# A decoder layer on eight cores: two loads split into contraction halves, zero products moved, and all engine orders rewritten

### What is the reference?

```python
def attn(x, W_q, W_kv, W_o):                  # spectral attention
    qf  = l2norm(fft(heads(x @ W_q.T)));  kvf = cumsum(l2norm(fft(heads(x @ W_kv.T))), axis=1)
    return merge(ifft(qf * kvf).real) @ W_o.T
def xattn(x, ctx, wq, wk, wv, wo, wk_ctx, wv_ctx, q_norm_w, k_norm_w):
    q = rope(rms_norm(x @ wq, q_norm_w));  k = rope(rms_norm(x @ wk, k_norm_w))
    k = concat(rms_norm(ctx @ wk_ctx, k_norm_w), k);  v = concat(ctx @ wv_ctx, x @ wv)
    return softmax(q @ k.T / sqrt(128) + causal_mask) @ v @ wo
def ffn(x, w_gate, w_up, w_down):             # mx: block-quantised operands
    return mx_linear(silu(mx_linear(x, w_gate)) * mx_linear(x, w_up), w_down)
x = layernorm(x + attn(x));  x = layernorm(x + xattn(x, ctx));  x = layernorm(x + ffn(x))
```

### Which lines change?

x and w_kv are loaded as two transfers each, one for each half of the contraction, with a semaphore for each; the features job runs both output tiles on one half before the other. ident and rope_q no longer come ahead of ctx_t. The first warm job has 46 products, not 32, and the third (42 products) leaves the head, where it stood beside the first, for a place ahead of iq 0. All four lists are rewritten.

```diff
-WARM, WARM_BANK = (32, 44, 42), (7, 2, 2)
+WARM, WARM_BANK = (46, 44, 42), (7, 2, 2)
 PE_ORDER = [
-    ("warm", 0), ("warm", 2), ("features", 0), ("project", 0), ("project", 1), ("features", 1), ("project", 2), ("project", 3), ("combine_out", 0),
-    ("residual_in", 0), ("residual_in", 1), ("cumsum", 0), ("k_ctx", 0), ("k_ctx", 1), ("k_ctx", 2), ("spec_turn", 0), ("v_ctx", 0), ("k_ctx", 3),
+    ("warm", 0), ("features", 0), ("features", 1), ("project", 0), ("project", 1), ("combine_out", 0), ("project", 2), ("project", 3), ("k_ctx", 0),
+    ("k_ctx", 1), ("k_ctx", 2), ("cumsum", 0), ("k_ctx", 3), ("residual_in", 0), ("spec_turn", 0), ("residual_in", 1), ("v_ctx", 0), ("v_ctx", 1),
...
-    ("k_select", 1), ("v_seq", 1), ("scores", 1), ("products", 0), ("scores", 2), ("scores", 3), ("scores", 4), ("products", 1), ("products", 2),
-    ("scores", 5), ("scores", 6), ("scores", 7), ("scores", 8), ("q_turn", 1), ("products", 3), ("products", 4), ("products", 5), ("scores", 9),
+    ("v_seq", 1), ("scores", 1), ("q_turn", 1), ("products", 0), ("scores", 2), ("scores", 3), ("products", 1), ("scores", 4), ("products", 2),
...
-    ("heads", 4), ("warm", 1), ("down_turn", 0), ("xq", 0), ("gate", 0), ("down_turn", 1), ("residual", 0), ("iq", 0), ("iq", 1), ("iq", 2),
-    ("down", 0), ("iq", 3), ("down", 1), ("down", 2), ("down", 3),
+    ("heads", 1), ("products_b", 23), ("o_turn", 3), ("heads", 2), ("o_turn", 4), ("heads", 3), ("fold", 0), ("heads", 4), ("down_turn", 0),
+    ("warm", 1), ("xq", 0), ("gate", 0), ("residual", 0), ("down_turn", 1), ("warm", 2), ("iq", 0), ("iq", 1), ("iq", 2), ("down", 0), ("iq", 3),
+    ("down", 1), ("down", 2), ("down", 3),
 ]
 ACT_ORDER = [
-    ("features", 0), ("square", 0), ("square", 1), ("high", 0), ("root", 0), ("features", 1), ("root", 1), ("high", 1), ("square", 2), ("m_out", 0),
+    ("high", 0), ("features", 0), ("high", 1), ("features", 1), ("square", 0), ("m_out", 0), ("square", 1), ("square", 2), ("square", 3), ("high", 2),
...
-    ("mx_abs", 10), ("o_turn", 3), ("o_turn", 4), ("ln_root", 2), ("root_table", 2), ("mx_abs", 11), ("silu_table", 0), ("xq", 1), ("down_turn", 0),
-    ("silu", 0), ("root_table", 1), ("down_turn", 1), ("iq", 0), ("iq", 1), ("iq", 2), ("iq", 3), ("ln_root", 3),
+    ("o_turn", 2), ("mx_abs", 10), ("o_turn", 3), ("o_turn", 4), ("mx_abs", 11), ("ln_root", 2), ("silu_table", 0), ("xq", 1), ("silu", 0),
+    ("down_turn", 0), ("root_table", 2), ("down_turn", 1), ("iq", 0), ("iq", 1), ("iq", 2), ("iq", 3), ("ln_root", 3),
 ]
 DVE_ORDER = [
-    ("tables", 0), ("norm_sum", 0), ("norm_sum", 1), ("unit", 0), ("unit", 1), ("low", 1), ("norm_sum", 2), ("norm_sum", 3), ("unit", 2), ("unit", 3),
-    ("product", 0), ("low", 2), ("product", 1), ("mx_scale", 0), ("stats", 0), ("stats", 1), ("scale", 0), ("scale", 1), ("mx_add", 0),
+    ("low", 1), ("tables", 0), ("norm_sum", 0), ("norm_sum", 1), ("norm_sum", 2), ("unit", 0), ("unit", 1), ("low", 2), ("unit", 2), ("norm_sum", 3),
+    ("product", 0), ("mx_scale", 0), ("unit", 3), ("product", 1), ("stats", 0), ("mx_add", 0), ("scale", 0), ("key_bias", 0), ("stats", 1),
...
-    ("mx_round", 10), ("mx_clip", 4), ("mid_norm", 0), ("centre", 0), ("quant_x", 0), ("mx_add", 11), ("mx_round", 11), ("mx_clip", 5), ("gate", 0),
+    ("mx_round", 10), ("halves", 0), ("mx_add", 11), ("mx_round", 11), ("mid_norm", 0), ("centre", 0), ("quant_x", 0), ("mx_clip", 5), ("gate", 0),
     ("fin", 0),
 ]
 LOADS = [
-    "ident", "rope_q", "ctx_t", "wk_ctx", "idft", "w_ot", "cum", "wv_ctx", "mask", "ffn0", "ffn3", "ffn1", "fold", "wq", "rope_k", "ffn2", "wk", "ffn4", "ffn5", "wv", "wo",
+    "ctx_t", "idft", "wk_ctx", "w_ot", "rope_q", "ident", "wv_ctx", "cum", "ffn1", "ffn2", "mask", "ffn0", "wk", "ffn3", "wq", "fold", "ffn4", "wv", "rope_k", "wo", "ffn5",
 ]
...
-            load(xt_in[:], "xt")
+            for k in range(KD):
+                sp.dma_start(xt_in[:, k * L:(k + 1) * L], a["xt"][:, k * L:(k + 1) * L]).then_inc(S[("d_xt0", "d_xt1")[k]], 16)
...
-            act.dma_start(w_in[:, 0].rearrange("p k j -> p (k j)"), a["w_kv"]).then_inc(S["d_w_kv"], 16)
+            for k in range(KD):
+                act.dma_start(w_in[:, 0, k], a["w_kv"][:, k * D:(k + 1) * D]).then_inc(S[("d_w_kv0", "d_w_kv1")[k]], 16)
...
-                    pe.wait_ge(S["d_w_q" if i else "d_w_kv"], 16)
-                    pe.wait_ge(S["d_xt"], 16)
-                    for t in range(KD):
-                        for k in range(KD):
+                    for k in range(KD):
+                        pe.wait_ge(S["d_w_q" if i else ("d_w_kv0", "d_w_kv1")[k]], 16)
+                        pe.wait_ge(S[("d_xt0", "d_xt1")[k]], 16)
+                        for t in range(KD):
                             last = pe.matmul(ps[:, i, t * L:(t + 1) * L], w_in[:, i, k, t * P:(t + 1) * P], xt[:, k],
-                                             start=(k == 0), stop=(k == KD - 1))
+                                             start=(k == 0 and t == 0), stop=(k == KD - 1 and t == KD - 1))
```

More of the change, by code:

```diff
@@ L46 @@
 O_BANK, OT_BANK, WO_BANK, MAG_BANK = (6, 5), 2, 3, 7
-WARM, WARM_BANK = (32, 44, 42), (7, 2, 2)
+WARM, WARM_BANK = (46, 44, 42), (7, 2, 2)
 PE_ORDER = [
-    ("warm", 0), ("warm", 2), ("features", 0), ("project", 0), ("project", 1), ("features", 1), ("project", 2), ("project", 3), ("combine_out", 0),
-    ("residual_in", 0), ("residual_in", 1), ("cumsum", 0), ("k_ctx", 0), ("k_ctx", 1), ("k_ctx", 2), ("spec_turn", 0), ("v_ctx", 0), ("k_ctx", 3),
-    ("spec_turn", 1), ("attn_out", 0), ("attn_out", 1), ("v_ctx", 1), ("v_ctx", 2), ("x1_turn", 0), ("k_sums", 0), ("v_ctx", 3), ("x1_turn", 1),
-    ("q_project", 0), ("q_project", 1), ("k_seq", 0), ("k_seq", 1), ("k_select", 0), ("q_turn", 0), ("v_seq", 0), ("k_sums", 1), ("scores", 0),
-    ("k_select", 1), ("v_seq", 1), ("scores", 1), ("products", 0), ("scores", 2), ("scores", 3), ("scores", 4), ("products", 1), ("products", 2),
-    ("scores", 5), ("scores", 6), ("scores", 7), ("scores", 8), ("q_turn", 1), ("products", 3), ("products", 4), ("products", 5), ("scores", 9),
[L58 to L63, removed]
-    ("heads", 4), ("warm", 1), ("down_turn", 0), ("xq", 0), ("gate", 0), ("down_turn", 1), ("residual", 0), ("iq", 0), ("iq", 1), ("iq", 2),
-    ("down", 0), ("iq", 3), ("down", 1), ("down", 2), ("down", 3),
@@ new lines @@
+    ("warm", 0), ("features", 0), ("features", 1), ("project", 0), ("project", 1), ("combine_out", 0), ("project", 2), ("project", 3), ("k_ctx", 0),
+    ("k_ctx", 1), ("k_ctx", 2), ("cumsum", 0), ("k_ctx", 3), ("residual_in", 0), ("spec_turn", 0), ("residual_in", 1), ("v_ctx", 0), ("v_ctx", 1),
+    ("attn_out", 0), ("v_ctx", 2), ("spec_turn", 1), ("k_sums", 0), ("attn_out", 1), ("x1_turn", 0), ("v_ctx", 3), ("k_select", 0), ("x1_turn", 1),
+    ("q_project", 0), ("k_seq", 0), ("k_seq", 1), ("q_project", 1), ("k_sums", 1), ("q_turn", 0), ("v_seq", 0), ("scores", 0), ("k_select", 1),
@@ new lines @@
+    ("v_seq", 1), ("scores", 1), ("q_turn", 1), ("products", 0), ("scores", 2), ("scores", 3), ("products", 1), ("scores", 4), ("products", 2),
+    ("scores", 5), ("products", 3), ("scores", 6), ("scores", 7), ("scores", 8), ("products", 4), ("scores", 9), ("products", 5), ("products", 6),
+    ("scores", 10), ("products", 7), ("scores", 11), ("scores", 12), ("scores", 13), ("products", 8), ("products", 9), ("products", 10),
+    ("scores", 14), ("o_turn", 0), ("scores", 15), ("scores", 16), ("products", 11), ("products", 12), ("products", 13), ("scores", 17),
@@ new lines @@
+    ("scores", 18), ("scores", 19), ("scores", 20), ("scores", 21), ("products", 14), ("products", 15), ("products", 16), ("scores", 22),
+    ("o_turn", 1), ("products", 17), ("products", 18), ("products", 19), ("scores", 23), ("products", 20), ("products", 21), ("products_b", 18),
+    ("products", 22), ("products", 23), ("products_b", 19), ("products_b", 20), ("o_turn", 2), ("heads", 0), ("products_b", 21), ("products_b", 22),
+    ("heads", 1), ("products_b", 23), ("o_turn", 3), ("heads", 2), ("o_turn", 4), ("heads", 3), ("fold", 0), ("heads", 4), ("down_turn", 0),
@@ L66 @@
+    ("warm", 1), ("xq", 0), ("gate", 0), ("residual", 0), ("down_turn", 1), ("warm", 2), ("iq", 0), ("iq", 1), ("iq", 2), ("down", 0), ("iq", 3),
+    ("down", 1), ("down", 2), ("down", 3),
 ]
 ACT_ORDER = [
-    ("features", 0), ("square", 0), ("square", 1), ("high", 0), ("root", 0), ("features", 1), ("root", 1), ("high", 1), ("square", 2), ("m_out", 0),
-    ("square", 3), ("root", 2), ("root", 3), ("high", 2), ("k_ctx", 0), ("k_ctx", 1), ("spec_turn", 0), ("k_ctx", 2), ("v_ctx", 0), ("spec_turn", 1),
@@ L70 @@
[L70 to L73, removed]
@@ L74 @@
-    ("exp", 12), ("exp", 13), ("mx_abs", 6), ("o_turn", 0), ("exp", 14), ("exp", 15), ("exp", 16), ("mx_abs", 7), ("exp", 17), ("exp", 18),
-    ("mx_abs", 8), ("o_turn", 1), ("exp", 19), ("exp", 20), ("exp", 21), ("exp_table", 0), ("mx_abs", 9), ("exp", 22), ("exp", 23), ("o_turn", 2),
```

(34 more changed lines are left out.)

### What does the profiler show before the change?

The page is one execution under the profiler, slowest core; times in us unless marked ns, Lnnn a source line. Parts: engine busy times, 40 slices in busy tenths (PEclk is TensorE's granted clock), DMA queues, the critical chain, the costliest instruction groups (busy, mean ns, idle before and its releaser), DMA issues.

```text
span 91.7 us, 1678 instructions; the slowest of 8 cores (91.0 to 91.7 us)
## 1 busy us (share of the span) xinstructions
PE 81.9 (89%) x563; PEld 59.0 (64%) x563; DVE 64.7 (71%) x157; ACT 54.9 (60%) x124; POOL 30.9 (34%) x27
## 2 busy tenths in 40 slices
PE   5999688999999999999999999999999899348940
PEld 5999466854484342882568889999788469118410
DVE  0002358799958788999989899876997738959331
ACT  0500287639867467577996975968835257767310
POOL 2000027000069202655093049985780061070000
PEclk9999999999999999999999999999999999985555
DMA  1879999999999999983000000000000000000000
GB/s 6 218 223 264 250 287 272 318 370 311 339 306 326 332 302 334 357 314 157 7 0 0 0 7 0 0 0 0 0 0 0 0 7 0 0 0 0 0 0 29
DMA packets 3894, 12.24 MB, mean 133 GB/s; under 512 B 688, under 2 KB 1328, under 8 KB 3632
## 3 DMA queue, kind: packets, MB, share of 16 engines
q1 hardware_dynamic: 3456, 11.83, 41.4%
q10 hardware_dynamic: 432, 0.33, 1.4%
HBM read 12.09 MB, written 0.07 MB: 133 GB/s over the span
## 4 chain that ended last, share of the span: by engine, by line
PE 70%; issue 14%; POOL 5%; ACT 4%; DVE 2%; POOLq 2%; ACTq 0%
PE ps L705 11%; PE ps L871 9%; PE ps L851 9%; PE ps L714 8%; POOL mx_s L325 4%; PE ps L803 4%; PE ps L795 4%; PE ps L721 4%; PE ps L729 3%; PE ps L956 2%; POOLq L101 2%; PE ps L774 2%; PE ps L754 2%; PE ps L812 2%; PE ps L825 2%
## 5 line engine op out<-in xcount | busy, mean ns | idle before, releaser
L325 POOL TENSOR_TENSOR mx_s<-mx_q,mx_blocks 128x1024 bf16<-128x1024 bf16 x6 | 11.5, 1912 | 17.2 <-DVE mx_q L651 17.2
L318 POOL TENSOR_TENSOR ffn<-ffn,mx_blocks 128x1024 f32<-128x1024 f32 x6 | 11.5, 1914 | 16.5 <-DVE mx_blocks L634 16.4
L429 ACT ACTIVATE probs<-ps,small 128x256 f32<-128x256 f32 x24 | 12.6, 566 | 5.2 <-PE ps L851 4.6
L871 PE MATMUL ps<-values,probs 128*128 128x129 f32 x96 | 13.1, 278 | 0.1
L871 PEld LDWEIGHTS ps<-values,probs 128*128 128x128 f32 x96 | 12.1, 191 | 1.6 <-ACT probs L429 0.7
L714 PE MATMUL ps<-warm 128*128 128x128 bf16 x118 | 9.7, 261 | 1.1 <-DVE warm L466 1.1
L714 PEld LDWEIGHTS ps<-warm 128*128 128x128 bf16 x118 | 9.4, 121 | 1.4 <-DVE warm L466 1.1
L639 DVE SCALAR_TENSOR_TENSOR ffn<-ps,ffn 128x512 f32<-128x512 f32 x12 | 8.1, 676 | 2.1 <-ACT ps L458 2.1
L851 PE MATMUL ps<-wk_ctx,k_ctx_t 128*128 128x256 f32 x32 | 8.7, 386 | 0.0
L647 DVE SCALAR_TENSOR_TENSOR mx_q<-ps,ffn 128x512 bf16<-128x512 f32 x12 | 8.2, 680 | 0.2
L458 ACT ACTIVATE ps<-ffn 128x512 f32<-128x512 bf16 x12 | 7.2, 601 | 1.6 <-DVE mx_q L647 1.5
(11 more groups left out here) (154 smaller groups left out, 161.6 us busy)
## 6 DMA issues: line engine op xcount, KB each, us to landing
ffn<-in_ffn SPq DMA_DIRECT2D x6, 512.0 KB, 18.3
wq<-in_wq SPq DMA_DIRECT2D x1, 2048.0 KB, 20.3
wo<-in_wo SPq DMA_DIRECT2D x1, 2048.0 KB, 27.1
ctx_t<-in_ctx_t SPq DMA_DIRECT2D x1, 512.0 KB, 9.1
wk_ctx<-in_wk_ctx SPq DMA_DIRECT2D x1, 512.0 KB, 10.1
wv_ctx<-in_wv_ctx SPq DMA_DIRECT2D x1, 512.0 KB, 11.6
wk<-in_wk SPq DMA_DIRECT2D x1, 512.0 KB, 21.8
wv<-in_wv SPq DMA_DIRECT2D x1, 512.0 KB, 23.8
```

The lines of the kernel that those rows point to most:

```text
L318: pool.tensor_tensor(by_block(ffn[:, i]), by_block(ffn[:, i]), per_block(mx_blocks[:, 1, i]), ALU.mult)\
L325: pool.tensor_tensor(by_block(mx_s[:, i % 2]), by_block(mx_q[:, i % 2]), per_block(mx_blocks[:, 2, i]), ALU.mult)\
L429: act.activation(probs[:, i], ps[:, SBANKS[i % 3], 0:GW], ACT.Exp, bias=other_bias if kt == KT - 1 else shift, scale=k_rms[:, kt * NKV + g ...
L871: last = pe.matmul(ps[:, o_bank(g, r), r * VW:(r + 1) * VW], probs[:, i, r * P:(r + 1) * P], values[:, kt, g], start=(i % KT == 0 and r == ...
```

### What were the times without the change?

| what | value |
|---|---|
| time, median of 3 | 95.46 us |
| the profiled execution: its own time / span of its slowest core | 94.6 / 91.7 us |
| busy: PE, DVE, ACT, POOL | 89%, 71%, 60%, 34% |
| PE busy in 26 to 46 us / 46 to 64 us / 72 to 83 us | 20.00 of 20 / 17.91 of 18 / 7.47 of 11 us |
| w_kv, xt issued at, landed after | 0.74 us and 5.6 us; 0.74 us and 5.4 us |
| ctx_t issued at, landed after | 2.59 us, 9.1 us |
| first exp: line 429 on the chain, table load included / the exp itself | 1.28 us at 44.91 / 0.57 us at 46.20 |
| q_turn 1 on the chain (line 964) | 0.44 us at 51.66 |
| last product of heads 4 ends, stats of the middle norm begin | 75.43, 75.48 us |
| granted TensorE clock: to 81 us / 81 to 82 / from 82 us to the end | 1.00 / 0.99 / 0.50 |

### Did it help?

The kernel now needs 3.0% more time.

| what | before | after |
|---|---|---|
| time, median of the runs that are compared | 95.31 us (94.25 to 95.52) | 97.86 us (97.85, 97.86, 98.08) |
| ratio after/before, 95% interval | | 1.0298 [1.0200, 1.0395] |
| profiled execution: time / slowest span | 94.6 / 91.7 us | 97.85 / 95.7 us |
| spans of the eight cores | 91.0 to 91.7 us | 92.6 to 95.7 us |

The kernel became slower by 3%, where 1.4 us of gain were forecast. Executions in which one die ran behind the other (most of them at a granted clock of about 0.82 and over 102 us), or that took over 1.5% more than the kernel's fastest, are left out of the comparisons everywhere, which leaves only one or two runs for some experiments.

The account below looks back on a forecast made before the run. TensorE was taken to bound the kernel from about 15 to 72 us, a chain of small steps the tail. 95.5 - 0.4 - 0.4 - 1.0 + 0.3, with a little clock gained, was put at 94.1 us, range 93.0 to 95.9.

Parts of the forecast that it names:

- Head: From the first features to k_ctx: k_ctx starts near 16.0 us where the same work ended at 16.4, about 0.4 us gained.
- the strongest way to lose: TensorE at its low rate in the head and in the zeros before iq 0: about 96.8 us; slower at all, chance 0.23.
- the second group of zeros at the low rate: Zero products placed ahead of iq 0, if run at the low clock, would hold iq 0 up by 2 us.
- TensorE is never idle for long from about 15 to 72 us: Between those times TensorE bounds the kernel, so the change can save only where TensorE waits.
- middle: At the first exp: q_turn 1 (0.44 us) moves into TensorE's wait, 0.4 us gained.
- the rest even: Apart from q_turn 1 moving into the wait for the first exp, nothing gained or lost in that stretch.
- Tail: Gate starts 1.0 us sooner with mx_add 11 and mx_round 11 ahead of the norm, if VectorE keeps up.
- 0.3 us lost to warm 2: Zero products ahead of iq 0 take about 2.5 us at full clock and may hold it up by 0.3 us.
- a little clock gained: At the end, the clock, 0.50 from 82 us before, may stay up; allowed for in rounding to 94.1 us.

### Why was the prediction wrong?

The kernel was forecast at 94.1 us (93.0 to 95.9), a gain of 1.4 us, and measured 97.86 against 95.31, 3.0% slower [2.0, 4.0]. The cause lies ahead of q_project (the first products with wq), in two parts that fall on different cores, so that nearly every core loses by one of them.

**The main cause: mx_scale 0 (block scales of the feed-forward weights) was moved ahead of product 1 (second half of the spectral product) in VectorE's list.** On the slowest core VectorE stood 2.18 us waiting for a weight chunk of the feed-forward layer, which nothing needed yet, then spent 3 us on its scales, while product 1 waited behind it and then took 2 us longer beside the GpSimd pass that the scales set off; TensorE, which needed product 1, idled 3.71 us (none before) and then ran at a granted clock of 0.50 for some 3 us. The first q_project came at 38.37 us, at most 33.19 before. With that one exchange made in the kernel before and nothing else, one execution took 99.4 us against 94.6, slowest span 96.4 against 91.7.

**The second: fewer zero products, with a wait behind the features.** With 46 zeros, not 74, the features (the first products of the layer) were done by 9.3 to 10.6 us, but project 0 couldn't start before 11.3 to 13.3, and six of eight cores ran at 0.50 for about 3.4 us between 11 and 19 us. Taking mx_scale 0 back alone gave 96.5 and 97.45 us; with 74 zeros as well it gave 94.1 to 95.4 us, a ratio of 1.0006 [0.9953, 1.0060] to the kernel before, and in the execution that was profiled no core had the low clock there. Together the two make up the loss. The 74 zeros both end later and leave a shorter wait (0.4 to 1.9 us, 1.7 to 3.1 in the changed kernel); which of the two keeps the clock up was not separated. Shortening the wait ahead of project alone, with both copies of the features ahead of the split of ctx_t on ScalarE, gave 96.4 and 96.9 us: project 0 started at 8.9 to 10.1 us, but TensorE then idled ahead of k_ctx, and six cores still had 0.50. wq, which landed at 33.0 to 36.3 us (28.6 to 30.5 before), was hidden behind them: the changed kernel never waited for it, but with them gone single cores did, for up to 2.6 us.

Step by step:

- *"Head: about 0.4 us gained."* The work was placed rightly: ctx_t landed at 9.8 us on core 2 (estimated 10.3) and project 0 started at 11.84 there (forecast 12.0). What held ScalarE was in the end wk_col, which the prediction hadn't read: 0.5 KB, but issued fourth on its queue (third before), it landed at 9.5 to 11.5 us, 0.1 to 0.7 us behind ctx_t on every core. On the two cores that kept their clock, k_ctx started at 15.4 and 15.5 us (forecast 16.0) and the gain was there. On the six others it was at 16.2 to 18.4. The clock was named as the strongest way to lose, at 96.8 us, and left out of the sum. Its part in the head came true; its other part, the second group of zeros at the low rate, didn't (2.51 us, at 1.00). The zeros' change of rate at 7 us was read from one core; on the others it came between 5 and 7 us.
- *"TensorE is never idle for long from about 15 to 72 us; middle: 0.4 gained by q_turn 1, the rest even."* This is the step that failed: what stands between k_ctx and q_project was put at nothing. There the slowest core waited 3.71 us and then ran at 0.50, and it reached q_project 5.2 us late. "The rest even" was said of the rewritten lists without following VectorE's between product 0 and product 1. The diff shows mx_scale 0 between them, and the trace before had its two reductions at 2.34 us with a wait for the chunk on two cores (0.40 us). On an engine that was busy 17.1 of 20 us (26 to 46 us) beside a TensorE without idle time, 3 us ahead of what TensorE needs next should have been priced. q_turn 1 did move into the gap of the first exp. But from q_project to the middle norm the slowest core took 43.2 us and not 42.3. ScalarE, in its list's order, waited up to 1.44 us for VectorE's mx_round with an exp behind it, and TensorE idled 0.97 us in that stretch and not 0.53; the other half of the 0.9 us isn't explained.
- *"Tail: gate 1.0 us sooner, 0.3 us lost to warm 2."* Right in kind, too small in size. From the stats of the middle norm to the gate it took 3.92 us, 4.99 before: 1.07 us gained. Warm 2 held iq up by 0.1 us at most. From iq to the last stats it took 1.96 us, 2.96 before, with the clock at 1.00 to the end where it had been 0.50 from 82 us on: 1.0 us, which the sum hardly counted. The tail gave 2.0 us, and from q_project to the end, all told, 1.2.

So the sum of the slowest span is 5.2 us lost ahead of q_project and 1.2 gained behind it (58.5 before, 57.3 after), 4.0 us as measured (95.7 - 91.7). The prediction's own terms, 95.5 - 0.4 - 0.4 - 1.0 + 0.3, give 94.0; a little clock gained would take that down, not up to 94.1.

The chain of waits of the changed kernel puts 24% on GpSimd and 16% on the transfer of an ffn chunk. The second is the real one: it is the wait inside mx_scale 0.

On the clock: core 2 had 1.00 before its wait of 3.71 us and 0.50 behind it. The Trainium skill (TensorE: Matmul & The Clock Gate, What's actually happening) says that the low rate is the default and that activity releases it, which the trace bears out, as the zero products went from 12 or 13 a microsecond to 20; it would add nothing to the times above.

On VectorE: two operations of product 1 with both inputs in SBUF took 0.55 and 1.98 us beside GpSimd's pass and 0.28 and 0.27 without it, while those with an input in PSUM (L559, L560) kept 0.42 and 0.41, on all eight cores. That agrees with the Trainium skill (GPSIMD Engine Reference, Specifications), by which GpSimd's way to SBUF is shared with VectorE and VectorE instructions with two SBUF inputs contend for it. The 2.0 us that it cost are more than the 1.43 us that TensorE waited on the six cores where the chunk had landed in time, so there it would hardly have waited without them; this is an estimate from the rows, and no run shows it.

What stays open: how much of the loss is each part's alone in the changed kernel. The slowest of eight cores takes the worst of three delays, and taking one away shows the next. The time with the exchange alone rests on one execution, and that with mx_scale 0 alone put back on two. With both parts undone the kernel only equals the one before, as q_project still starts at 33.0 to 34.8 us and not 32.2 to 33.2; waits for wq of 0.2 to 0.9 us on three cores are a part of that, and the rest wasn't looked into.

### What carries over to other kernels?

When an order is rewritten, list for each engine what now stands between the inputs of the engine that has no idle time, and price it with its own waits: work for later that waits for a transfer costs its wait, its duration, and what its consumers then contend for. Count idle time of TensorE beyond its length, as the products behind it may run at half the clock; zero products are cheap where they fill it, and cutting them ahead of a wait that they covered is not free. With eight cores read all of them: different cores may lose by different causes, and repairing the one on the slowest core shows only the distance to the next.

### What did the runs show of the hardware?

- A wait can cost more than itself. In the kernel before with mx_scale 0 ahead of product 1, five cores waited 1.5 to 2.1 us and kept a clock of 1.00; three waited 3.1 to 3.6 us and had 0.50 for about 3 us behind it, and their q_project started 2.3 to 3.6 us later than the others'. The length of the wait alone doesn't decide it: in the changed kernel with mx_scale 0 put back, one core waited 3.53 us behind the features and kept 1.00, and another waited 1.69 us and had 0.50 for over 3 us.
- The low rate at the start isn't in the granted clock: the record says 1.00 from the first microsecond, but the zero products of the kernel before ran at 12 to 13 a microsecond, against 20 to 22 later. The change came at 7 us on the slowest core and as early as 5 us on another.
- The same program gets its transfers at different times on each core: wk_col, 0.5 KB, took 7.4 to 9.3 us to land in the changed kernel, 5.5 to 7.5 before, and wq landed at 33.0 to 36.3 us.
